# Attention output normalised once per sequence, score banks taken in turn, and loops written out

**Profiler page.** One profiled execution on the slowest core, in us unless ns is written; L12 is line 12 of the kernel. 1 busy time (PEld: TensorE's weight loads), 2 busy tenths in 40 slices (PEclk: granted clock), 3 DMA queues, 4 the chain that ended last, 5 costly groups with the idle time before them and its releaser, 6 DMA issues.

```text
span 568.9 us, 15103 instructions
## 1 busy us (share of the span) xinstructions
PE 532.5 (94%) x4191; PEld 332.1 (58%) x4191; DVE 500.3 (88%) x2220; ACT 367.0 (65%) x709; POOL 241.8 (43%) x494
## 2 busy tenths in 40 slices
PE   6999999999999999999989998998989999999996
PEld 3888888888853233333333333333323588888886
DVE  4899999998999999999999998999992388888876
ACT  3665567556532687777787776778778555555552
POOL 1217645764556555445454544545454311111100
PEclk8999999999999899999999998999999999999999
DMA  9600122043261222111221121111000000000001
GB/s 245 145 2 19 38 55 56 9 131 83 57 118 50 58 58 59 56 50 43 59 58 41 46 57 46 40 57 30 2 4 3 1 1 20 20 19 18 19 19 37
DMA packets 24963, 27.46 MB, mean 48 GB/s; under 512 B 6224, under 2 KB 20560, under 8 KB 24784
## 3 DMA queue, kind: packets, MB, share of 16 engines
q1 hardware_dynamic: 22544, 25.78, 17.3%
q10 hardware_dynamic: 2368, 1.12, 0.7%
HBM read 18.10 MB, written 8.39 MB: 47 GB/s over the span
## 4 chain that ended last, share of the span: by engine, by line
PE 62%; DVE 17%; issue 8%; ACT 4%; POOL 3%; ACTq 0%; DVEq 0%; POOLq 0%
PE bank L382 15%; PE bank L546 11%; DVE bank L1065 8%; PE bank L483 7%; PE bank L475 6%; PE bank L364 5%; PE bank L366 4%; PE bank L365 4%; DVE row_max L1065 4%; PE bank L556 3%; PE bank L337 2%; PE bank L566 1%; ACT prob L807 1%; DVE x L975 1%; DVE acc L975 1%
## 5 line engine op out<-in xcount | busy, mean ns | idle before, releaser
L1065 DVE CUSTOM_DVE_ANT_0 bank<-bank,mask 128x512 f32<-128x512 f32 (+3 forms) x512 | 233.9, 523 | 6.4 <-PE bank L475 6.1
L807 ACT ACTIVATE prob<-bank 128x512 f32<-128x512 f32 x320 | 181.4, 603 | 61.8 <-PE bank L483 59.1
L1213 POOL TENSOR_SCALAR_AFFINE_SELECT prob<-prob 128x256 f32<-128x256 f32 x256 | 101.2, 408 | 117.8 <-ACT prob L807 116.2
L475 PE MATMUL bank<-kst,qst 61*128 61x512 bf16 (+3 forms) x512 | 112.1, 305 | 18.7 <-DVE row_max L1065 18.1
L975 DVE SCALAR_TENSOR_TENSOR acc<-bank,weight,acc 128x128 f32<-128x128 f32 x384 | 111.2, 343 | 16.2 <-PE bank L382 13.4
L483 PE MATMUL bank<-qst,kst 64*128 64x512 bf16 (+3 forms) x512 | 106.6, 303 | 2.3 <-ACT prob L807 1.6
L382 PEld LDWEIGHTS bank<-w,hidden 128*128 128x128 f32 x768 | 100.0, 192 | 9.9 <-issue 2.2
L714 ACT ACTIVATE hidden<-bank,b 128x512 f32<-128x512 f32 x96 | 66.3, 690 | 57.5 <-PE bank L366 57.5
L382 PE MATMUL bank<-w,hidden 128*128 128x128 f32 x768 | 102.4, 276 | 0.4 <-DVE acc L975 0.4
L546 PE MATMUL bank<-prob,v_win 128*9 128x512 f32 (+3 forms) x1024 | 93.2, 438 | 2.4 <-ACT xt_a L819 2.4
L483 PEld LDWEIGHTS bank<-qst,kst 64*128 64x128 bf16 x512 | 36.4, 94 | 82.3 <-ACT prob L807 65.2
(11 more groups left out here) (108 smaller groups left out, 715.5 us busy)
## 6 DMA issues: line engine op xcount, KB each, us to landing
qk_parts_dram<-qk_parts SPq DMA_DIRECT2D x48, 128.0 KB, 2.3
qst<-qk_parts_dram SPq DMA_DIRECT2D x64, 64.0 KB
kst<-qk_parts_dram SPq DMA_DIRECT2D x32, 96.0 KB
kst<-qk_parts_dram SPq DMA_DIRECT2D x32, 64.0 KB
qst<-qk_parts_dram SPq DMA_DIRECT2D x64, 32.0 KB
out<-x SPq DMA_DIRECT2D x8, 256.0 KB, 2.3
kst<-qk_parts_dram SPq DMA_DIRECT2D x32, 32.0 KB
x<-in_x SPq DMA_DIRECT2D x2, 256.0 KB, 4.0
```

The source lines that it names most:

```text
L475: yield nc.tensor.matmul(sm[S_USES[k]][:, col:col + width], qst[par][rows, h, i * P:(i + 1) * P], kst[par][rows, h, 0:width], start=True, ...
L807: nc.scalar.activation(prob[t % 2][:, k * T:(k + 1) * T], st[ST_USES[k]][:, :], ACT.Exp, scale=SCALE).then_inc(st_taken, 1)
L1065: last = nc.vector.tensor_tensor_reduce(out=scores, in0=scores, in1=mask[:, T - width:T], scale=1.0, scalar=NEG, op0=ALU.add, op1=ALU.max, ...
L1213: nc.gpsimd.affine_select(out=out, in_=out, compare_op=ALU.is_ge, fill=0.0, base=0, pattern=pattern, channel_multiplier=-1).then_inc(causa ...
```

**Starting point.**

| what | value |
| --- | --- |
| median of three executions | 575.41 us |
| the profiled execution's own time | 571.39 us |
| its span | 568.9 us |
| TensorE matmul (PE) busy | 532.5 us, 94% |
| VectorE (DVE) busy | 500.3 us, 88% |
| ScalarE (ACT) busy | 367.0 us, 65% |
| GpSimd (POOL) busy | 241.8 us, 43% |
| chain that ended last | PE 62%, DVE 17%, issue 8%, ACT 4%, POOL 3% |

**Computes.**

```python
x = x + 0.5 * ffn(layernorm(x))
x = x + attn(layernorm(x))
x = x + 0.5 * ffn(layernorm(x))

# ffn: 8 experts, each token's two best gate scores are the weights
scores = xf @ W_gate + b_gate
topk_val, topk_idx = top_k(scores, 2)
w = einsum('nk,nke->ne', topk_val, one_hot(topk_idx, 8))
h = relu(einsum('nd,edh->neh', xf, W1) + b1)
out = einsum('ned,ne->nd', einsum('neh,ehd->ned', h, W2) + b2, w)

# attn: 16 heads of 8 channels, rotary q and k
s = einsum('bhqd,bhkd->bhqk', q, k) / sqrt(8)
p = softmax(where(causal, s, -inf), axis=-1)
out = einsum('bhqk,bhkd->bhqd', p, v).reshape(b, t, d) @ Wo.T
```

**Modification.** There are three parts. The middle sequences of TensorE, ScalarE and GpSimd are written out instead of looped. Both kinds of score bank are taken by one running count modulo three. The division by the denominator is moved: ScalarE copies each step's transposed sums from PSUM to `o_sb`, VectorE forms the reciprocals of all 16 heads once per sequence, and GpSimd multiplies once per sequence. After the last sequence, the transposes back and the output projection stand at later places among the first expert step's matmuls.

```diff
@@ buffers and bank order
-        o_rcp = sb("o_rcp", [P, C, HG])
+        o_sb, o_rcp = sb("o_sb", [P, C, H, VW]), sb("o_rcp", [P, C, H])
...
-        S_USES = (0, 1, 2, 0, 1, 2, 0, 1, 2, 1)
-        S_SINCE = [next(d for d in range(1, BANKS) if S_USES[(k - d) % BANKS] == S_USES[k]) for k in range(BANKS)]
-        S_FREE = max(S_SINCE)
-
-        ST_USES = (2, 0, 1, 2, 1, 0, 1, 2, 0, 1)
-        ST_SINCE = [next(d for d in range(1, BANKS) if ST_USES[(k - d) % BANKS] == ST_USES[k]) for k in range(BANKS)]
-        ST_FREE = max(ST_SINCE)
+        FREE = 3
...
+        RECIPROCALS_AT = 3
...
+        def bank_of(half, par, t, k):
+
+            return SEQ_BANKS * (2 * half + par) + BANKS * t + k
@@ tensor
-                    yield nc.tensor.matmul(sm[S_USES[k]][:, col:col + width], ...
+                    yield nc.tensor.matmul(sm[bank_of(half, par, t, k) % FREE][:, col:col + width], ...
...
-                pe.wait_ge(s_taken, n + 1 + S_FREE - S_SINCE[k])
+                pe.wait_ge(s_taken, bank_of(half, par, t, k) + 1)
...
-                pe.wait_ge(st_taken, n + 1 + ST_FREE - ST_SINCE[k])
+                pe.wait_ge(st_taken, bank_of(half, par, t, k) + 1)
...
             def to_channels(half, par):
-                pe.wait_ge(out_taken, 6 * (2 * half + par) + 5)
+                pe.wait_ge(scaled, 2 * half + par + 1)
                 transposes(t1, o_tok).then_inc(out_psum, 1)
...
-            with pe.Fori(0, B // 2 - 1) as i:
+            for i in range(B // 2 - 1):
...
-                     (lambda: to_tokens(*last_seq, STEPS - 1), lambda: to_channels(*last_seq), lambda: output(*last_seq)))
+                     (lambda: to_tokens(*last_seq, STEPS - 1), lambda: None, lambda: None, lambda: to_channels(*last_seq),
+                      lambda: None, lambda: output(*last_seq)))
@@ scalar
+            def take_tokens(half, par, t):
+
+                w = 2 * half + par
+                act.wait_ge(out_psum, 6 * w + t + 1)
+                if t == 0:
+                    act.wait_ge(scaled, w)
+                    settled(act)
+                nc.scalar.copy(o_sb[:, :, HG * t:HG * (t + 1), :],
+                               t1[:, :].rearrange("p (c h v) -> p c h v", c=C, h=HG)[:, :, :, 0:VW]).then_inc(out_taken, 1)
...
                     if exists(*here):
                         exponential(*here, k)
+                    if k == TOKENS_AT[t] and exists(*out_of):
+                        take_tokens(*out_of)
...
-            with act.Fori(0, B // 2 - 1) as i:
+            for i in range(B // 2 - 1):
@@ vector
-            def normalised(half, par, t):
+            def reciprocals(half, par):
                 w = 2 * half + par
-                o = t1[:, :].rearrange("p (c h v) -> p c h v", c=C, h=HG)
-                dve.wait_ge(out_psum, 6 * w + t + 1)
-                nc.vector.reciprocal(o_rcp[:], o[:, :, :, DH]).then_inc(rcp_done, 1)
-                dve.wait_ge(rcp_done, STEPS * w + t + 1)
-                nc.vector.tensor_tensor(o_tok[:, :, HG * DH * t:HG * DH * (t + 1)].rearrange("p c (h d) -> p c h d", h=HG),
-                                        o[:, :, :, 0:DH],
-                                        o_rcp[:].rearrange("p c (h o) -> p c h o", o=1).to_broadcast([P, C, HG, DH]),
-                                        ALU.mult).then_inc(out_taken, 1)
+                dve.wait_ge(out_taken, 6 * w + 5)
+                dve.wait_ge(scaled, w)
+                settled(dve)
+                nc.vector.reciprocal(o_rcp[:], o_sb[:, :, :, DH]).then_inc(rcp_done, 1)
...
-                    if k == TOKENS_AT[t] and exists(*out_of):
-                        normalised(*out_of)
+                    if k == RECIPROCALS_AT and t == 1 and exists(*out_of):
+                        reciprocals(*out_of[:2])
@@ gpsimd
+            def scale_tokens(half, par):
+
+                w = 2 * half + par
+                pool.wait_ge(rcp_done, w + 1)
+                settled(pool)
+                nc.gpsimd.tensor_tensor(o_tok[:].rearrange("p c (h d) -> p c h d", h=H), o_sb[:, :, :, 0:DH],
+                                        o_rcp[:].rearrange("p c (h o) -> p c h o", o=1).to_broadcast([P, C, H, DH]),
+                                        ALU.mult).then_inc(scaled, 1)
...
+                    if pair == 0 and t == 1 and exists(*out_of):
+                        scale_tokens(*out_of[:2])
...
-            with pool.Fori(0, B // 2 - 1) as i:
+            for i in range(B // 2 - 1):
```

More of the change, by code:

```diff
@@ L158, in build @@
         pv_psum, pv_taken = sem("pv_psum"), sem("pv_taken")
-        out_psum, out_taken, rcp_done = sem("out_psum"), sem("out_taken"), sem("rcp_done")
+        out_psum, out_taken, rcp_done, scaled = sem("out_psum"), sem("out_taken"), sem("rcp_done"), sem("scaled")
         stored = sem("stored")
@@ L474, in s_products @@
                     rows = slice(row_tile(t), row_tile(t) + MAX_ROW)
-                    yield nc.tensor.matmul(sm[S_USES[k]][:, col:col + width], qst[par][rows, h, i * P:(i + 1) * P],
+                    yield nc.tensor.matmul(sm[bank_of(half, par, t, k) % FREE][:, col:col + width], qst[par][rows, h, i * P:(i + 1) * P],
                                            kst[par][rows, h, 0:width], start=True, stop=True)
@@ L482, in st_products @@
                     h, rows = HG * (t % 2) + 2 * pair + hh, slice(row_tile(t), row_tile(t) + TILE)
-                    yield nc.tensor.matmul(st[ST_USES[k]][:, col:col + width], kst[par][rows, h, j * P:(j + 1) * P],
+                    yield nc.tensor.matmul(st[bank_of(half, par, t, k) % FREE][:, col:col + width], kst[par][rows, h, j * P:(j + 1) * P],
                                            qst[par][rows, h, j * P:T], start=True, stop=True)
@@ L489, in s_waits @@
                     pe.wait_ge(stacked[par][t], (half + 1) * STACK)
-                n = SEQ_BANKS * (2 * half + par) + BANKS * t + k
-                pe.wait_ge(s_taken, n + 1 + S_FREE - S_SINCE[k])
+                pe.wait_ge(s_taken, bank_of(half, par, t, k) + 1)
             def st_waits(half, par, t, k):
@@ L640, in gate_start @@
                 if k == 2:
-                    pe.wait_ge(s_taken, SEQ_BANKS * B + S_FREE)
+                    pe.wait_ge(s_taken, SEQ_BANKS * B + FREE)
                 elif k == 5:
@@ L656, in _ @@
             slot(B // 2, 0, 0)
-            pe.wait_ge(st_taken, SEQ_BANKS * B + ST_FREE)
+            pe.wait_ge(st_taken, SEQ_BANKS * B + FREE)
             pe.wait_ge(max_sb, STEPS * B)
@@ L723, in ffn_head, with ffn_body @@
                     beside[1]()
-            def ffn_body(f, g, par, has_next, has_qkv):
+            def ffn_body(f, g, par, has_next, has_qkv, beside={}):
                 s = ffn[f]
@@ L728, in ffn_body @@
                     relu(f, g, e)
+                    if e in beside:
+                        beside[e]()
                     if e == 3:
@@ L806, in exponential @@
                 act.wait_ge(st_psum, SEQ_BANKS * w + BANKS * t + k + 1)
-                nc.scalar.activation(prob[t % 2][:, k * T:(k + 1) * T], st[ST_USES[k]][:, :], ACT.Exp,
+                nc.scalar.activation(prob[t % 2][:, k * T:(k + 1) * T], st[bank_of(half, par, t, k) % FREE][:, :], ACT.Exp,
                                      scale=SCALE).then_inc(st_taken, 1)
@@ L838, in slot @@
                         beside()
-            act.sem_inc(st_taken, ST_FREE)
+            act.sem_inc(st_taken, FREE)
             act.sem_inc(pv_taken, 1)
@@ L858, in _ @@
             slot(B // 2, 0, 0)
-            ffn_head(1, 0, (lambda: None, lambda: take_channels(*last_seq)))
-            ffn_body(1, 0, 0, True, False)
+            ffn_head(1, 0, (lambda: take_tokens(*last_seq, STEPS - 1),))
+            ffn_body(1, 0, 0, True, False, {3: lambda: take_channels(*last_seq)})
             def ffn_step(g, par, has_next):
@@ L1004, in _ @@
                 dve.sem_inc(ffn[f]["taken"], 2)
-            dve.sem_inc(s_taken, S_FREE)
+            dve.sem_inc(s_taken, FREE)
             dve.sem_inc(qk_taken, 1)
@@ L1063, in maxima @@
                     at = (2 * pair + hh) * C + i
-                    scores = sm[S_USES[k]][:, col:col + width]
+                    scores = sm[bank_of(half, par, t, k) % FREE][:, col:col + width]
                     last = nc.vector.tensor_tensor_reduce(out=scores, in0=scores,
@@ L1123, in _ @@
             slot(B // 2, 0, 0)
-            normalised(*last_seq, STEPS - 1)
-            ffn_step(1, 0, 0, True, False, (lambda: None, lambda: add_output(*last_seq)))
+            ffn_step(1, 0, 0, True, False, (lambda: reciprocals(*last_seq), lambda: None, lambda: None, lambda: None,
+                                            lambda: None, lambda: add_output(*last_seq)))
             for g in range(1, B):
@@ L1219, in split_maxima @@
                 m, rest, parts = row_max[:, t % 2], max_rest[:, t % 2], max_parts[:, t % 2]
-                pool.wait_ge(s_taken, BANKS * step + BANKS + S_FREE)
+                pool.wait_ge(s_taken, BANKS * step + BANKS + FREE)
```

(6 more changed lines are left out.)

**Forecast.** The prediction took VectorE to set the pace in mid-attention, with TensorE the next limit. From 575.4 us it took 9 for the relief and 2 for banks and loops, added 1 for copies: about 565 us, range 557 to 574.

**Outcome.** Faster: a run takes 1.1% less time than it did.

The kernel after takes 565.73 us (median of 20 executions, 563.74 to 571.37), and the kernel before, measured beside it, 572.0 us (median of 20, 569.35 to 578.57). The ratio is 0.989, with a 95% interval of 0.9864 to 0.9917: the change makes the kernel faster by 1.1%. The profiled execution of the kernel after took 568.13 us and its span is 566.2 us, against 568.9 us before. The ratios are worked out from all the other executions and can differ by some thousandths from the quotient of the two medians beside them.

The account below looks back on a forecast made before the run.

Parts of the forecast that it names:

- the first term: In attention, taking each step's reciprocal and product from VectorE relieves it of about 14 us, of which 9 us shows.
- the next limit: In mid-attention, TensorE, busy 54.89 of 60 us, limits the pace after VectorE, about 4 us in 60 behind.
- The second term: In attention, taking banks evenly in threes and removing three loop turns by written-out loops saves 2 us for both.
- The third term: ScalarE gains 32 copies of about 0.3 us each; some delay an exponential, costing 1 us.
- The way to the other side: ScalarE's exponentials hold TensorE, 10 us of copies and transpose waits land on the path, instruction fetches add: about 582 us.

**Why the prediction was right or wrong.**

The time came out where it was forecast (565 us forecast, 565.73 measured, range 557 to 574) and in the direction forecast, but for another cause, and with a smaller difference. That the number fits is luck. The forecast took 10 us off a median of 575.4 us, and with more executions the kernel before stood at 572.0 us, so that the measured gain is 6.3 us: a start 3.4 us too high and a gain 3.7 us too large cancelled.

**The main cause.** It is the even order of the PSUM banks that VectorE empties. With the loops written out and the division left on VectorE, making only these banks even took a sequence from 32.33 to 31.49 us of attention, as good as with both kinds of bank even (31.48 us), and the latter kernel as a whole measured 0.9841 of the time before. The whole change has 31.44 us. In 160 us of attention TensorE's wait at the tenth bank of the steps went from 8.7 to 0.1 us. Part of it came up at other banks, so that its waits for row maxima went from 11.2 to 8.1 us and its idle time as a whole from 13.9 to 9.6 us.

**The step that failed** is the first term: 9 us for taking the reciprocal and the product from VectorE, because it was nearly full. Its sizes were sound. VectorE lost 12.9 us, 17.3 less eight reciprocals of 547 ns (about 14 was said; its busy time of the whole execution fell by 11.8, from 500.3 to 488.5 us), ScalarE's copy took 292 ns (0.3 us was said), and GpSimd's product 1.1 us (1.3 was said, from a row that is a subtraction of two full operands and not a product). But none of it reached the time. With the loops written out, the division moved and the old banks, a sequence took 32.61 us, not less than the 32.33 of the loops alone, and the kernel 1.0018 of the time before. With even banks it took 31.44 us against 31.48 without the division moved. "58.38 us busy of 60" was read as "VectorE sets the pace". But with the maxima's banks even, VectorE did more per 160 us (698 instructions instead of 678) while it still divided, so it had not been the limit. What held the pace was TensorE, stopped at the tenth bank of each step until VectorE had freed the bank of two uses earlier. That VectorE showed as nearly full all the same, because TensorE's work reached it in an order that just kept it going, is argued and not shown. Where the freed time went is shown by its waits in the whole change, 240 to 400 us, by shape:

```profile
L1077 DVE CUSTOM_DVE_ANT_0 bank<-bank,mask 128x256 f32<-128x256 f32 x80 | 33.4, 458 | 5.2 <-PE bank L474 5.2
```

With the same banks and the division on VectorE this wait is 0.0 us: most of the relief became a wait for TensorE's matmuls. The forecast had named TensorE as the next limit, at about 4 us in 60 behind. The two were nearer than that, since both kernels end at 31.4 to 31.5 us a sequence, the one without the relief with VectorE busy for 158.11 us of 160, the whole change with 153.58. That TensorE's fixed order sets this floor is argued from these waits and from its share of the chain. It was not tried by itself.

**The second term was mis-sized.** Even banks and loops together got 2 us. The banks are worth 0.85 us a sequence, about 5 us over the six that lie between marks, and the loops by themselves nothing that could be measured (0.9991, 0.9946 to 1.0037). The row that held this was at hand: the 18.1 us for which TensorE stood idle for the row maxima were put down to VectorE's load, and a view by shape would have shown that in 160 us 7.6 of 10.2 us stand at the 256-wide matmuls, the shape of a bank that returns after two. The third term, 1 us back for ScalarE's copies, no run singles out.

**What was not foreseen** is the end. The forecast said that GpSimd's product comes well ahead of the transposes that need it. For seven sequences it did, as TensorE never waited for it. For the last it didn't. All four kernels with the division moved take 1.2 to 2.1 us longer from where the seventh sequence's output is added to the end than the others (the 2.1 with about 2 us at half clock in it). The last sequence's division passes through four engines, and the first expert step has to carry it. The timeline of the whole change:

```profile
450.50 0.54 DVE L1087 RECIPROCAL o_rcp<-o_sb 128x64 f32<-128x64 f32 x1
...
451.23 1.07 POOL L1245 TENSOR_TENSOR o_tok<-o_sb,o_rcp 128x512 f32<-128x512 f32 x1 [8.14 <-DVE o_rcp L1087]
452.26 1.02 POOL L1145 TENSOR_TENSOR ln_f_rstd<-ln_f_var,minus_half 128x4 f32<-128x4 f32 x1
452.35 0.42 PEld L336 LDWEIGHTS bank<-ident,o_tok 128*128 128x128 f32 x4 [1.48 <-POOL o_tok L1245]
452.35 0.66 PE L336 MATMUL bank<-ident,o_tok 128*128 128x128 f32 x4 [1.24 <-POOL o_tok L1245]
```

VectorE comes to the reciprocals only at 450.50 us, behind its first expert's sum. GpSimd's product ends at 452.30 us, and TensorE stands 1.24 us for it. In this part of the trace that is TensorE's only wait that the kernel with loops and even banks alone does not have, and TensorE is busy equally long in both (130.2 us): it is the 1.3 us that the end is longer.

**The way to the other side.** The forecast named ScalarE's copies and the fetching of written-out programs, at 582 us. The copies fit (ScalarE was busy 48.98 us of 60), and written-out programs cost nothing. The danger was the reverse one: with the division moved and the loops kept, the kernel took 583.85 us, and writing out GpSimd's loop alone took 3.8 us off (580.04 us). GpSimd stood still for 5.7 us at a loop turn, TensorE waited 4.07 us for it, and behind that wait the granted clock was at half for 10 us. So two parts of the change pay for the third. The loops do nothing alone, and are worth 1.5% once GpSimd is in the path (1.0173 to 1.0018). The division brings nothing in attention and costs 1.3 us at the end. Whether the kernel with loops and even banks alone (0.9841) is truly faster than the whole change (0.989) isn't settled. Their intervals overlap, and at like clock both took about 564 us.

**What to carry to other kernels.**

An engine that is 97% busy need not be the one that sets the pace. Where producer and consumer share a few banks, look by bank or by shape at where the producer's waits fall. If they pile up at one position, look at the distance at which that bank comes back. Here the even order cost nothing and gave the whole gain, while taking work off the consumer only made it wait. If an even order doesn't divide the loop, write the loop out for that reason. And before work is moved to an engine with spare time, ask what that engine feeds: GpSimd had half its time free, but it prepares the row maxima that TensorE waits for, and at the end of the stage nothing hid the hand-over from VectorE to GpSimd to TensorE.

**What the runs showed of the hardware.**

- The granted clock at the entry of attention, where TensorE mixes zero matmuls with waits for VectorE, fell to 0.50 in every profile, 1.2 of 2.4 GHz, at other times in other executions: from 170 to 183 us after, from 183 to 189 us before. Such drops also came in the middle of attention: from 346.7 to 350.1 us before, behind TensorE waits of 0.42, 0.19 and 0.23 us from 343.7 us on, and from 290 to 300 us with the division moved and the loops kept, behind a wait of 4.07 us. In the two profiles the difference at the entry goes with the 4.3 us between the first marks, and the longer executions of each kernel have the lower mean clock: of the kernel after, 0.989 to 0.994 below 565 us and 0.974 to 0.982 above 568 us. The Trainium skill, page "TensorE: Matmul & The Clock Gate", section "Part 1: The HAM clock gate (the "warmup" mystery)", says that this gate was measured at its half and its full level only, and that the phase of its switching varies from run to run. The rows agree, 0.50 and 1.00, with values between only where a stretch holds a switch.
- With the division moved, GpSimd stood 5.7 us at a loop turn without any wait that the profile shows, while three packets of the instruction queue were moved, and didn't with the same loop written out.
- A reciprocal of 128x64 from SBUF took 547 ns and one of 128x16 from PSUM 250 ns. GpSimd multiplied 128x512 with one operand broadcast in 1075 ns, and subtracted two full operands of that size in 1283 ns.
